# A causal mask written into the score banks by ScalarE instead of a matmul

## What was changed

ScalarE writes the mask, broadcast over four heads, into a score bank with a copy, and signals a new semaphore. The masks for steps 2 to 7 are written in slots 0 to 5, after the exponentials that last read that bank and after the slot's expert work; those of steps 0 and 1 in slot 12 of the round before, when q and k have been read out of the banks. All three score passes accumulate onto what is in the bank. TensorE's wait for the exponentials becomes a wait for the mask. In the projections into the same banks, only the first matmul of a bank starts it and only the last one stops it.

```diff
+        mask_ready = sem("mask_ready")
...
+            def lay_mask(bank):
+                act.activation(b_s[bank][:].rearrange("p (j n) -> p j n", j=4),
+                               mask_b[:].unsqueeze(1).broadcast_to([P, 4, P]), ACT.Copy).then_inc(mask_ready, 1)
...
                             act.activation(tn[:, n % 2, :], b_g[n % 2][:, 0:GT], ACT.Tanh, scale=0.5).then_inc(tanh_done, 1)
+                    if a is not None and t < STEPS - 2:
+                        act.wait_ge(exp_done, at(a, 4 * STEPS, 4 * (t + 1)))
+                        lay_mask(t % 2)
+                    if e is not None and t == 12:
+                        act.wait_ge(q_ready, at(e, KT, KT))
+                        lay_mask(0)
+                        act.wait_ge(k_ready, at(e, KT, KT))
+                        lay_mask(1)
...
-                                    [x[:, kt, :] for x in zT], start=(kt == 0), stop=(kt == KT - 1))
+                                    [x[:, kt, :] for x in zT], start=(m == 0 and kt == 0), stop=(m == KT - 1 and kt == KT - 1),
+                                    skip_group_check=True)
...
-                if q >= 2:
-                    pe.wait_ge(exp_done, at(a, 4 * STEPS, 4 * (q - 1)))
-                pe.matmul(b_s[q % 2][:], ident_b[:], mask_b[:].unsqueeze(1).broadcast_to([P, 4, P]), start=True, stop=False)
+                pe.wait_ge(mask_ready, at(a, STEPS, q + 1))
                 t, heads = c // 2, slice(c % 2 * 4, c % 2 * 4 + 4)
                 m = passes(b_s[q % 2][:], [x[:, t, SEQ * s:SEQ * s + SEQ] for x in qT],
-                           [kbd[:, part, s, t, heads, :].rearrange("p j n -> p (j n)") for part in range(2)], start=False)
+                           [kbd[:, part, s, t, heads, :].rearrange("p j n -> p (j n)") for part in range(2)], start=False, skip_group_check=True)
```

## What the kernel has to compute

```python
q = (x @ Wq.T + bq).reshape(B, S, N_HEADS, D_K)      # likewise k and v
scores = jnp.einsum('bqhd,bkhd->bhqk', q, k) * SCALE
scores = jnp.where(mask, scores, jnp.float32(-10000.0))
attn = jax.nn.softmax(scores, axis=-1) + jnp.float32(1e-09)
ctx = jnp.einsum('bhqk,bkhd->bqhd', attn, v).reshape(B, S, D_MODEL)
...
h = h + attn_block(layernorm(h))
h = h + ffn(layernorm(h))
```

## Where the time went without the edit

| what | value |
|---|---|
| time, median of 3 runs | 3309.23 us (3305.65 to 3310.52) |
| profiled execution's own time | 3311.83 us |
| its span | 3310.0 us |
| granted TensorE clock, mean | 0.988 |
| TensorE matmul busy | 2937.8 us (89%) |
| VectorE busy | 2552.2 us (77%) |
| ScalarE busy | 1789.9 us (54%) |
| TensorE idle before a mask pass at a loop boundary, without a releaser (waits between 400 and 3100 us) | 43.9 us in 13 waits, longest 4.0 us |
| GpSimd busy | 1450.1 us (44%) |

### One profiled run, no edit

The page is one execution under the profiler, slowest core; times in us unless marked ns, Lnnn a source line. Parts: engine busy times, 40 slices in busy tenths (PEclk is TensorE's granted clock), DMA queues, the critical chain, the costliest instruction groups (busy, mean ns, idle before and its releaser), DMA issues.

```text
span 3310.0 us, 79176 instructions
## 1 busy us (share of the span) xinstructions
PE 2937.8 (89%) x25216; PEld 2623.9 (79%) x25216; DVE 2552.2 (77%) x5948; ACT 1789.9 (54%) x6982; POOL 1450.1 (44%) x1941
## 2 busy tenths in 40 slices
PE   0006999999999999999999999999999999999998
PEld 0005888888888888888888888888888888888887
DVE  8986777777778777877878787777877787787874
ACT  1004665555556565656556555556656565555654
POOL 3002544444444444544444444444444454444443
PEclk9999999999999999999999999999999999999999
DMA  9751111101110111111101110111011111110110
GB/s 300 236 164 23 24 27 24 27 18 27 24 27 21 24 24 27 22 24 24 27 21 24 24 27 18 27 25 27 21 24 24 26 22 24 24 27 21 24 21 11
DMA packets 115868, 130.37 MB, mean 39 GB/s; under 512 B 13408, under 2 KB 103776, under 8 KB 115424
## 3 DMA queue, kind: packets, MB, share of 16 engines
q1 hardware_dynamic: 99488, 101.84, 13.6%
q0 software_dynamic: 6144, 16.79, 1.8%
q10 hardware_dynamic: 9792, 6.24, 0.7%
HBM read 74.48 MB, written 16.78 MB: 28 GB/s over the span
## 4 chain that ended last, share of the span: by engine, by line
PE 80%; DVE 9%; issue 6%; ACT 3%; DMA 1%; POOL 1%; DVEq 0%; SPq 0%; POOLq 0%; ACTq 0%
PE b_g L854 9%; PE b_g L856 8%; PE b_g L855 8%; PE b_pt L887 6%; PE b_s L856 5%; PE b_s L855 5%; PE b_s L854 5%; PE b_y L854 5%; PE b_y L855 4%; PE b_ct L902 4%; PE b_y L856 4%; PE b_s L873 3%; DVE lows L569 3%; PE b_m L1021 2%; PE b_ct L1002 1%
## 5 line engine op out<-in xcount | busy, mean ns | idle before, releaser
L457 ACT ACTIVATE early<-b_s,nm 128x128 f32<-128x128 f32 x2048 | 725.5, 367 | 343.1 <-DVE nm L651 335.5
L376 POOL TENSOR_TENSOR hh_lo<-late,hh_hi 128x256 fp32r<-128x256 f32 x640 | 476.4, 744 | 675.6 <-ACT hh_hi L470 669.6
L854 PE MATMUL b_g<-z2T_hi,gu_w_hi 128*128 128x256 f32 x2560 | 763.5, 298 | 0.0
L856 PE MATMUL b_g<-z2T_hi,gu_w_lo 128*128 128x256 f32 x2560 | 718.7, 281 | 0.0
L855 PE MATMUL b_g<-z2T_lo,gu_w_hi 128*128 128x256 f32 x2560 | 715.8, 280 | 0.0
L372 POOL TENSOR_TENSOR late<-late 128x256 f32<-128x256 f32 x512 | 388.9, 760 | 662.1 <-ACT late L537 313.1
L695 DVE SCALAR_TENSOR_TENSOR late<-late,b_g 128x256 f32<-128x256 f32 x640 | 267.7, 418 | 381.0 <-ACT late L545 380.9
L854 PEld LDWEIGHTS b_g<-z2T_hi,gu_w_hi 128*128 128x128 f32 x2560 | 487.6, 190 | 29.4 <-issue 24.8
L855 PEld LDWEIGHTS b_g<-z2T_lo,gu_w_hi 128*128 128x128 f32 x2560 | 487.8, 191 | 0.0
L856 PEld LDWEIGHTS b_g<-z2T_hi,gu_w_lo 128*128 128x128 f32 x2560 | 486.4, 190 | 0.0
L457 ACT ACTIVATION_READ_ACCUMULATOR early<-b_s,nm 128x1 f32 x2048 | 416.0, 203 | 0.0
(11 more groups left out here) (150 smaller groups left out, 7255.2 us busy)
## 6 DMA issues: line engine op xcount, KB each, us to landing
early<-in_table SPq DMA_DIRECT2D x58, 866.5 KB, 4.4
kbd<-early SPq DMA_DIRECT2D x512, 64.0 KB, 2.5
out<-late SPq DMA_DIRECT2D x64, 256.0 KB, 2.1
late<-in_table,gi POOLq DMA_INDIRECT x128, 2.9
late<-in_down ACTq DMA_DIRECT2D x1, 1024.0 KB, 11.1
late<-in_gate ACTq DMA_DIRECT2D x2, 512.0 KB, 9.6
late<-in_up ACTq DMA_DIRECT2D x2, 512.0 KB, 9.9
late<-in_wq ACTq DMA_DIRECT2D x1, 256.0 KB, 5.7
```

Source lines behind the costliest of these rows:

```text
L376: pool.tensor_tensor(hh[1][:, u % HBUF, :], hw[:, u % 2, :], hh[0][:, u % HBUF, :].bitcast(F32), ALU.subtract).then_inc(h_lo, 1)
L457: act.activation(pr[:, q % PRS, j, :], b_s[q % 2][:, SEQ * j:SEQ * j + SEQ], ACT.Exp, bias=nm[:, q, j:j + 1], accum_out=sm[:, s, hd:hd + 1 ...
L854: pe.matmul(dst, lhs[0], rhs[0], start=start, stop=False, **kw)
L856: return pe.matmul(dst, lhs[1], rhs[0], start=False, stop=stop, **kw)
```

## Timing with the edit

Change in run time: +1.6%.

| what | before | after |
|---|---|---|
| time, median of 4 runs each | 3309.88 us | 3360.12 us |
| ratio, 95% interval | | 1.0157 (1.0139 to 1.0174) |
| profiled span | 3310.0 us | 3363.8 us |
| ScalarE busy | 1789.9 us | 2047.0 us |
| TensorE matmul busy | 2937.8 us | 2895.9 us |

The change costs 50 us. Two parts of the page after: the busy line of the engines, and the chain that ended last by engine (shares of the span).

A forecast was written before the change was run, and what follows sets the result against it. TensorE bounds the loop, but not in every slot. Per pair +1.15 - 0.47, about +0.65 us; 51 x 0.65 - 13 x 0.7 gives about +24 us, so 3330 us was predicted, range 3275 to 3350.

The forecast's parts named there:

- The new wait at the head of a round: Slot 0: first mask queues on ScalarE behind the fourth routing-weight copy; scores end about 1.05 us later, later masks 0.1 us.
- The savings of slots 0 to 5 are swallowed: Slots 0 to 5: what TensorE saves there becomes a longer wait for the second normalised layer, already 0.59 us.
- the ring: Slots 0 to 2: VectorE and ScalarE cycle through maximum, exponentials, tanh, gate products, next maximum; one turn takes 3.73 us.
- Only the passes of slots 6 and 7 pay, about 0.47 us a pair: Slots 6 and 7: only the mask passes removed here shorten the time, about 0.47 us per pair of sequences.
- The loop boundaries: At 13 loop boundaries TensorE returns some 3.4 us late anyway and hides the mask; -0.7 us taken at each.
- The strongest other side: Ring not binding: TensorE keeps all 120 us, pays only slot 0's wait (69 us), about 3258 us; chance of faster 0.2.

## Afterwards

### Why the prediction was right in direction and half in size

The forecast was 3330 us with a range up to 3350 us; 3360.12 us was measured. A round is the pass of all engines through 13 slots, 64 in all; undisturbed are the rounds that the jump of the loop (every fourth round) doesn't touch. The passes are the matmuls that wrote the mask, 0.235 us each and eight in a round.

**The new wait at the head of a round: right, and the main cause.** The prediction said that the first mask has to queue on ScalarE behind the last copy of routing weights, so that the first scores end about 1.05 us later, with 0.1 us more for later masks. The stretch from the last weight-spreading matmul to the transposes behind the scores grew from 1.17 to 2.36 us, by 1.19 us a round. (The prediction's own terms, 1.35 us for the mask and three passes in place of the 0.94 us of four, give 1.12 us and not 1.05.) That is the cause of the loss: with the first two masks written one slot earlier, and all 512 mask copies kept, the stretch is 1.17 us again and the kernel takes 3286.5 us instead of 3360.12. With ScalarE writing only those two masks in the late place, the undisturbed rounds are 1.21 us longer than before and the kernel takes 3381.59 us. The mask copies themselves cost little: with the first two a slot earlier an undisturbed round is 0.06 us longer than with no mask at all (46.03 against 45.97 us).

**The savings of slots 0 to 5 are swallowed: right, but not only at the wait that it named.** The prediction read a ring of maximum, exponentials, tanh and gate products at 3.73 us a turn, and let the savings become a longer wait for the second normalised layer in slot 5. Even with no mask at all, an undisturbed round is only 0.14 us shorter (the whole kernel 29 us, 3278.8 against 3307.54 us), of 1.88 us that the passes took, and the exponentials start at the same moments to within 0.2 us. Shortening the ring's maximum from 684 to 285 ns (VectorE looks at 32 of the 128 keys) raised the worth of the removed passes from 21 to 72.6 us. Where they go: per round the waits of the weight loads grew by 0.40 us at the normalised layer (20.4 to 43.2 us over 57 rounds), but by 0.66 us already in slot 4 (3.4 to 41.0 us), at transposes of probabilities. The 0.59 us that the prediction read before the change came from one round; the matmul row of that kernel has this wait in 16 rounds of 57.

**"Only the passes of slots 6 and 7 pay, about 0.47 us a pair": the step that failed.** They paid nothing. The prediction let the ring end at the second normalised layer, in slot 5. But it goes on: the transposes of the probabilities in slots 6 and 8 wait for exponentials and for the previous copy out of their bank, and these waits took what the passes gave. Their weight loads waited 35.7 us in 57 rounds after the change, against 6.1 us before; the difference is 0.52 us a round. The kernel with no mask and no mask copies shows the same: from the transposes of the second normalised layer to its end an undisturbed round takes 28.26 us there, and 28.25 us with the passes. After the change an undisturbed round became 0.15 us longer outside its first stretch (44.94 to 45.09), where -0.47 and the 0.1 us for the later masks would have made it 0.37 shorter. So a round costs +1.34 us, where +0.65 was forecast, and 51 rounds make +68 us instead of +33. Of the 0.69 us that were missed, 0.52 belong to this step, 0.14 to the wait at the head and the rest to rounding.

**The loop boundaries: right sign, too small.** The prediction took -0.7 us, without a working, for each of 13 rounds that end in the loop's jump, because TensorE comes back late there and hides the mask. Measured were -1.19 us (50.00 to 48.81), together -15 us. With no mask anywhere such a round was 2.09 us shorter, so the gain comes with the missing mask pass and not with ScalarE's mask. About half of those 2.09 us is a shorter stop: before the change TensorE stood behind the jump for 3.4 us on average, without any mask for 2.3 us. After the change it stood for 2.5 us, and in 8 of the 13 places the mask came last, so it is nearly hidden there and not wholly. Why the stop is shorter without the pass, and how much of the rest is the clock, stays open; before the change TensorE ran at a granted clock of 0.50 (1.2 GHz) for some 4 us behind each stop.

The sum closes: 51 x 1.34 - 13 x 1.19 = +53 us, and the profiled spans differ by 53.8 us.

**The strongest other side** (the ring isn't binding, about 3258 us) is refuted by the run without a mask: even with no wait at the head and no copy to pay for, removing the passes won 29 us of the 120 (3307.54 to 3278.8 us).

### What to carry to other kernels

Taking work off the busiest engine pays only in the stretches where that engine itself ends last; a run that leaves the work out altogether gives the ceiling, here 29 us instead of 120. Moving an operation to an idle engine also moves it into that engine's queue: look for the instruction just ahead of it there, and whether that one waits for the engine that is to be relieved. The two masks that were needed first belonged a slot earlier, where the queue was empty; written there, the same change wins 21 us (3307.54 to 3286.5) instead of costing 50.

When following a ring of engines, follow it to its last consumer. The first wait on it that the trace shows need not be the last that will appear when the busy engine gets faster.

### What the runs showed of the hardware

TensorE's matmul rows and its weight-load rows size the same wait differently. For the second normalised layer the matmuls of the kernel before recorded 10.1 us in 16 waits, their weight loads 20.4 us in 46. In undisturbed rounds the idle time before these transposes is 0.30 us on average in the matmul rows and 0.52 us in the weight-load rows. With a maximum over 32 instead of 128 keys, which only shortens the work of VectorE, they started 0.34 us earlier in the round (17.86 to 17.52 us behind the transposes that follow the first scores), which lies between the two. The Trainium skill, page "Perfetto Trace Analysis", section "Summary: the profiler window per engine type", says that the profiler's end of a matmul is an estimate. The trace agrees with that in so far as the two rows differ: 10.1 against 20.4 us.

After the loop's jump TensorE's first instruction came late with no releaser in the profile, 43.9 us in 13 waits before the change and 29.7 us in 13 with no mask at all. The Trainium skill, page "Runtime: NRT & Kernel Launch", section "Instruction fetch mechanics", says that a taken branch to a target outside the fetched window stalls until it is fetched. The trace agrees in so far as these 13 stops fall on the jumps; that they are fetches no row shows. In one kernel (ScalarE writing the first two masks only) a second stop followed soon after the jump in all 13 passes (21.3 us together). One of 1.82 us ended 3 us after the first scores had started, with a granted clock of 0.50 behind it. Such rounds took 50.89 us on average, against 48.23 us with all masks on ScalarE.
